# Expert products of a macaron block: native fp32 with the weights stationary, in place of three split products

## What was changed

Gate and up become native fp32 products with the roles exchanged: the expert's weights are stationary, in pieces of 128 columns, and the turned x is moving. Gate and up then come out already turned (512 features in four pieces on the partitions, tokens along the columns), so hact is what `down` needs as its stationary side, and `turn_h`, `hT_copy` and `hT` go. The stationary side is read from fixed places: `w_now` has three slots of one expert's gate and up weights; ACT (`gate_weights`) and DVE (`up_weights`) copy the tile's expert into a slot two tiles ahead, each reading the expert's number into registers of its own. The split of weights and of x goes with all its helpers. x has two banks and three slots, hact three slots.

At the start, SP loads constants before x, and loads `w_down` in halves, the first after the stores of xn, the second after the first gather. ACT normalises all four groups. `keep_clock` calls take the place of `split_weights`; one of 6 matmuls at the end of the Mamba layer goes. In `statistics` the two one-source operations become two-source ones with constants in SBUF. HEAD and TAIL become 6 and 3.

```diff
-HEAD, TAIL = 7, 2
+HEAD, TAIL = 6, 3
-TURN_AHEAD, TURN_H_AFTER, DOWN_AFTER = 2, 1, 2
+TURN_AHEAD, DOWN_AFTER = 2, 2
+X_SLOTS, W_SLOTS, H_SLOTS = 3, 3, 3
-X_BANK, GATE_BANK, UP_BANK, HT_BANK, RESULT_BANK = 0, (1, 3), (2, 6), 7, (4, 5)
+X_BANK, GATE_BANK, UP_BANK, RESULT_BANK = (0, 7), (1, 3), (2, 6), (4, 5)
-        w_hi = sb("w_hi", [P, E, GU], F32R)
-        w_lo = sb("w_lo", [P, E, GU], F32R)
+        w_gate_up = sb("w_gate_up", [P, E, GU])
+        w_now = sb("w_now", [P, W_SLOTS, GU])
...
 SP
+            def load_down(experts):
+                sp.dma_start(w_down[:, experts, :], experts_in[:, experts, GU:WCOLS]).then_inc(down_loaded, 16)
                 if l == 0:
+                    load_down(slice(0, E // 2))
                     sp.wait_ge(gathered[0], 16)
-                    sp.dma_start(w_down[:], experts_in[:, :, GU:WCOLS]).then_inc(down_loaded, 16)
+                    load_down(slice(E // 2, E))
...
 POOL
-            pool.tensor_scalar(minus_ident[:], ident, -1.0, None, ALU.mult).then_inc(minus_ident_ready, 1)
-            rsqrt(0, 0, 2)
-            mean_shift(0, 0)
-            normalise(0, 1)
-            rsqrt(0, 2, 2)
-            normalise(0, 2)
-            normalise(0, 3)
+            for g in range(0, GROUPS, 2):
+                rsqrt(0, g, 2)
+                mean_shift(0, g, 2)
...
 ACT
+                def gate_weights(t, slot):
+                    at = act.snap(act_expert[slot % UNROLL], min_val=0, max_val=E - 1) * GU
+                    if past(t0 + t - W_SLOTS + 1):
+                        act.wait_ge(gate_done, t0 + t - W_SLOTS + 1)
+                    act.wait_ge(w_loaded, 16 * E)
+                    nc.scalar.copy(w_now[:, slot % W_SLOTS, 0:F], flat_gate_up[:, bass.ds(at, F)]).then_inc(w_gate_ready, 1)
                 def step(i, slot, rounds):
+                    if within(i + TURN_AHEAD + 1):
+                        read_expert(i + TURN_AHEAD + 1, slot + TURN_AHEAD + 1)
                     act_gelu(i, slot)
-                    if past(i - TURN_H_AFTER + 1):
-                        hT_copy(i - TURN_H_AFTER, slot - TURN_H_AFTER)
                     if within(i + TURN_AHEAD):
-                        x_hi(i + TURN_AHEAD, slot + TURN_AHEAD)
+                        gate_weights(i + TURN_AHEAD, slot + TURN_AHEAD)
+                        x_copy(i + TURN_AHEAD, slot + TURN_AHEAD)
...
 PE
-                def split_product(acc, slot, expert, first):
-                    hi, lo = (w[:, bass.ds(expert + first, F)] for w in (flat_hi, flat_lo))
-                    pe.matmul(acc, xT_hi[:, slot % 3, :], hi, start=True, stop=False)
-                    pe.matmul(acc, xT_hi[:, slot % 3, :], lo, start=False, stop=False)
-                    return pe.matmul(acc, xT_lo[:, slot % 3, :], hi, start=False, stop=True)
+                def through_w(bank, slot, first):
+                    for f in range(FC):
+                        m = pe.matmul(ps[:, bank, f * P:(f + 1) * P],
+                                      w_now[:, slot % W_SLOTS, first + f * P:first + (f + 1) * P],
+                                      xT[:, slot % X_SLOTS, :], start=True, stop=True)
+                    return m
                 def gate(t, slot):
                     pe.wait_ge(xT_ready, t0 + t + 1)
+                    pe.wait_ge(w_gate_ready, t0 + t + 1)
...
                 def step(i, slot, rounds):
                     up(i, slot)
-                    if past(i - TURN_H_AFTER + 1):
-                        turn_h(i - TURN_H_AFTER, slot - TURN_H_AFTER)
                     if within(i + TURN_AHEAD):
                         turn_x(i + TURN_AHEAD, slot + TURN_AHEAD, rounds(TURN_AHEAD))
...
                 keep_clock(4, Y_BANK[1])
                 turn_group(2, 0)
                 logits(1, 0)
-                keep_clock(6, Y_BANK[1])
                 turn_group(2, 1)
...
             keep_clock(4, START_BANK)
-            split_weights(1)
             pe.wait_ge(consts_rest_s, 16)
+            keep_clock(6, START_BANK)
             prefix(0)
-            split_weights(2)
-            split_weights(3)
+            keep_clock(10)
             onehot(0)
-            split_weights(4)
...
 DVE, statistics
                 if negate:
-                    dve.tensor_scalar(neg_mean[:, grp(g)], mv[:, grp(g), 0], -1.0, None, ALU.mult)
-                dve.tensor_scalar(var[:, grp(g)], mv[:, grp(g), 1], EPS, None, ALU.add).then_inc(ready_sem, 1)
+                    dve.tensor_tensor(neg_mean[:, grp(g)], mv[:, grp(g), 0], neg_one[:, grp(g)], ALU.mult)
+                dve.tensor_tensor(var[:, grp(g)], mv[:, grp(g), 1], eps[:, grp(g)], ALU.add).then_inc(ready_sem, 1)
 DVE, route
-                if l == 0:
-                    lo_part(0, slice(0, GU), 2)
-                else:
+                if l:
                     input_statistics(3, True)
 DVE, ffn
+                def up_weights(t, slot):
+                    at = dve.snap(dve_expert[slot % UNROLL], min_val=0, max_val=E - 1) * GU
+                    if past(t0 + t - W_SLOTS + 1):
+                        dve.wait_ge(up_done, t0 + t - W_SLOTS + 1)
+                    dve.wait_ge(w_loaded, 16 * E)
+                    dve.tensor_copy(w_now[:, slot % W_SLOTS, F:GU], flat_gate_up[:, bass.ds(at + F, F)]).then_inc(w_up_ready, 1)
                 def step(i, slot, rounds):
+                    if within(i + TURN_AHEAD + 1):
+                        read_expert(i + TURN_AHEAD + 1, slot + TURN_AHEAD + 1)
                     h_act(i, slot)
-                    if within(i + TURN_AHEAD):
-                        x_lo(i + TURN_AHEAD, slot + TURN_AHEAD)
                     if past(i - DOWN_AFTER + 1):
                         y_copy(i - DOWN_AFTER, slot - DOWN_AFTER, rounds(-DOWN_AFTER))
+                    if within(i + TURN_AHEAD):
+                        up_weights(i + TURN_AHEAD, slot + TURN_AHEAD)
```

More of the change, by code:

```diff
@@ L714, in mamba @@
                         decay(GROUPS - 1, n + 1)
[L716 to L723 removed]
+            act_expert = [act.alloc_register(f"act_expert_{r}") for r in range(UNROLL)]
             act.wait_ge(gate_centred, 1)
@@ L881, in turn_h @@
                             pe.wait_ge(hact_done, 2 * (t0 + t) + f // 2 + 1)
-                        m = pe.transpose(ps[:, HT_BANK, f * P:(f + 1) * P], hact[:, slot % 2, f * P:(f + 1) * P], ident)
-                    m.then_inc(h_turned, 1)
-                def down(t, slot):
-                    expert = weights_at(slot, FC * D)
-                    pe.wait_ge(hT_ready, t0 + t + 1)
-                    if past(t0 + t - 1):
-                        pe.wait_ge(y_ready, t0 + t - 1)
-                    for f in range(FC):
-                        m = pe.matmul(ps[:, RESULT_BANK[slot % 2], 0:D], hT[:, slot % 3, f * P:(f + 1) * P],
+                        m = pe.matmul(ps[:, RESULT_BANK[slot % 2], 0:D], hact[:, slot % H_SLOTS, f * P:(f + 1) * P],
                                       flat_down[:, bass.ds(expert + f * D, D)], start=(f == 0), stop=(f == FC - 1))
```

183 lines of the change are left out of this document (63 added, 120 removed).

## The program it belongs to

```python
x = x + 0.5 * ffn(layernorm(x), gate_w, gate_up_w, down_w)
x = x + mamba(layernorm(x), ...)
x = x + 0.5 * ffn(layernorm(x), gate_w, gate_up_w, down_w)

def ffn(x, gate_w, gate_up_w, down_w):        # 8 experts, 2 per row, F = 512
    probs = softmax(x @ gate_w.T)
    topw, sel = top_k(probs, 2); topw = topw / sum(topw)
    gu = einsum('th,efh->etf', x, gate_up_w)  # 2 F = 1024 columns per expert
    gate, up = gu[..., :F], gu[..., F:]
    expert_out = einsum('etf,ehf->eth', up * gelu(gate), down_w)
    return einsum('eth,te->th', expert_out, combine)   # combine: topw at sel
```

## Baseline

| | |
|---|---|
| median of 3 runs | 467.99 us (467.0 to 468.95) |
| the profiled execution | 467.3 us, span 465.5 us |
| busy, share of the span | PE 89%, PEld 63%, DVE 63%, ACT 55%, POOL 61% |
| first expert phase, first gather to last put | 27.7 to 151.5 us |
| second expert phase, the same | 331.0 to 449.4 us |
| mean granted TensorE clock | 0.942 |

### Profiler output for the unedited kernel

How to read it: one execution, slowest core, us unless ns; L and a number is a source line. 1 busy time by engine, 2 the same in 40 slices (tenths; PEclk the granted TensorE clock), 3 DMA queues, 4 the chain that set the end, 5 groups by cost and what they waited for, 6 DMA issues and landing times. The chain is left out here.

```text
span 465.5 us, 8761 instructions
## 1 busy us (share of the span) xinstructions
PE 412.2 (89%) x2164; PEld 292.6 (63%) x2165; DVE 293.2 (63%) x758; ACT 254.2 (55%) x580; POOL 286.2 (61%) x270
## 2 busy tenths in 40 slices
PE   8968999999998499898989979998899999999940
PEld 6537888888887244444334333474488888888830
DVE  4953444444444594999999999997544444444416
ACT  4753554444455537686686766556345544555414
POOL 4955777777634124569688697773477757775330
PEclk9886999999999599899999999998799999999975
DMA  7735111111200500000000000001121111111015
GB/s 265 281 97 201 47 46 43 46 45 43 43 20 12 180 0 1 1 0 0 1 1 0 0 0 0 1 2 68 46 53 49 45 37 47 46 46 32 27 44 228
DMA packets 11241, 25.00 MB, mean 54 GB/s; under 512 B 3405, under 2 KB 3668, under 8 KB 11216
## 3 DMA queue, kind: packets, MB, share of 16 engines
q1 hardware_dynamic: 6224, 15.38, 9.0%
q0 software_dynamic: 4992, 9.32, 7.4%
HBM read 17.34 MB, written 8.26 MB: 55 GB/s over the span
## 5 line engine op out<-in xcount | busy, mean ns | idle before, releaser
L1249 DVE TENSOR_TENSOR hidden<-ps,hidden 128x256 f32<-128x256 f32 x156 | 58.9, 419 | 91.3 <-ACT hidden L582 71.4
L429 POOL DMA_INDIRECT expert_rows<-ysb,put_i x78 | 78.6, 1007 | 50.9 <-DVE ysb L1257 32.5
L421 POOL DMA_INDIRECT xg<-xn_rows,get_i x78 | 80.0, 1026 | 43.4 <-issue 30.3
L481 POOL TENSOR_TENSOR shared<-ring_space,shared 128x512 f32<-128x512 f32 x64 | 81.9, 1290 | 32.8 <-DVE ring_space L1344 27.7
L582 ACT ACTIVATE hidden<-ps 128x256 f32<-128x256 f32 x156 | 51.4, 382 | 75.2 <-PE ps L863 75.2
L891 PE MATMUL ps<-w_down,hT 128*128 x624 | 82.4, 275 | 0.0
L1002 PE MATMUL ps<-shared,consts 128*128 128x512 f32 x128 | 69.4, 623 | 8.3 <-POOL shared L481 7.6
L891 PEld LDWEIGHTS ps<-w_down,hT 128*128 128x128 f32 x624 | 75.8, 192 | 0.1
L861 PE MATMUL ps<-w_hi,xT_hi 128*128 x156 | 69.9, 448 | 1.9 <-DVE xT_lo L1240 1.6
L589 ACT COPY hT<-ps 128x512 f32<-128x512 f32 x78 | 45.7, 586 | 35.8 <-PE ps L882 35.8
L862 PE MATMUL ps<-w_lo,xT_hi 128*128 x156 | 62.8, 402 | 0.0
(11 more groups left out here) (153 smaller groups left out, 588.5 us busy)
## 6 DMA issues: line engine op xcount, KB each, us to landing
w_lo<-in_experts SPq DMA_DIRECT2D x8, 512.0 KB, 9.4
ring_space<-expert_rows SPq DMA_DIRECT2D x6, 512.0 KB, 5.0
xn_rows<-xn SPq DMA_DIRECT2D x8, 256.0 KB, 2.4
w_down<-in_experts SPq DMA_DIRECT2D x1, 2048.0 KB, 10.0
xg<-xn_rows,get_i POOLq DMA_INDIRECT x78, 2.7
expert_rows<-ysb,put_i POOLq DMA_INDIRECT x78, 2.3
x<-in_x_rows SPq DMA_DIRECT2D x4, 256.0 KB, 3.7
gate<-expert_rows SPq DMA_DIRECT2D x2, 512.0 KB, 6.8
```

What stands on the lines that cost most here:

```text
L421: pool.indirect_dma_start(out=xg[:, r, :], out_offset=None, in_=xn_dram[l], in_offset=bass.IndirectOffsetOnAxis(ap=get_i[:, t:t + 1].bitca ...
L429: pool.indirect_dma_start(out=y_dram[l], in_=ysb[:, t % RING, :], in_offset=None, out_offset=bass.IndirectOffsetOnAxis(ap=put_i[:, t:t + 1 ...
L481: pool.tensor_tensor(hc[:, n % 4, :], hs[:, n % 4, :], c_row[:, n % 4, :], ALU.mult).then_inc(hc_ready, 1)
L1249: dve.tensor_tensor(hact[:, slot % 2, half], ps[:, UP_BANK[slot % 2], half], gelu[:, slot % 2, half], ALU.mult).then_inc(hact_done, 1)
```

## A guess before measuring

PE's own work per tile, plus what stands between the phases, was taken as the bound. Savings of 4.7 (tiles), 2.9 (start), 0.3 (second phase) and 1.1 (scan end) sum to 9.0 us: about 459 us, 8-in-10 range 454.5 to 466.

## On the chip

The edit saved 1.3% of the run time.

The changed kernel takes 462.19 us as the median of 4 runs (459.64 to 462.56), the kernel before beside it 467.55 (467.0 to 468.95, 4 runs): ratio 0.9869, 95% interval 0.9827 to 0.9912. It is faster, by 5.4 us in the medians and 6.1 by the ratio, where 9.0 were summed up. Run again in a later series it took 460.2 (458.97 to 462.25, 6 runs) beside 466.61. The profiled execution shown here took 462.56 with a span of 460.8, against 467.3 and 465.5.

The account below looks back on a forecast made before the run.

Parts of the forecast that it names:

- The period: Mid-phase, gate to gate: PE's time per tile falls from 2.84 to 2.78 us, saving 4.7 us over 78 tiles.
- The rival of 0.120 per record: Gate and up on PE: 16 records at 0.120 lose 0.08 us per tile; 470 us in all, chance 0.07.
- Copies: Per-tile weight copies on ACT (0.65 us) and DVE (0.68 us) are hidden and cost PE nothing.
- POOL beside DVE's copy: Expert phases: DVE's copy costs POOL 0.2 us per tile (ends 0 and 0.80), POOL needing 2.85; the lag is hidden.
- The third rival: Expert phases: DVE's copy costs POOL 0.80 us per tile, making POOL the bound; slower, 472.5 us, chance 0.08.
- Cover of 12.6 us: Expert phases: gets go out six tiles ahead, so POOL may lag 12.6 us without holding PE.
- Start: First phase: gather 0 at 25.6, gate 0 at 29.3, turn for gather 2 at 33.5; 2.9 us saved, ends 2.1 and 6.
- same crowding: First phase: if the w_down load crowds gather 2 as before, its turn comes at 34.3.
- the first rival: First phase: the clock holds at the start, 3 us more gained; 456 us, chance 0.12.
- End of the scan: Before the second phase: removing six clock-keeping matmuls from the chain saves 1.1 us, ends 0 and 1.3.
- DVE's hold: End of the scan: DVE's 0.95 us hold at 309.48 may go too, with nothing counted for it.
- The second rival: Start not won, gathers landing late, or second phase at 1.2 GHz for some us; 462.5 us, chance 0.13.

Follow-up runs that it names:

- warm: Changed kernel with more clock-keeping matmuls (20 instead of 10 behind each prefix sum, 12 instead of 4 before the first gather lands): 460.67 us, ratio 0.986.
- no_fill: Changed kernel without per-tile weight copies; three slots filled once serve all tiles: 459.71 us, ratio 0.9859.
- up_twice: Changed kernel with DVE's per-tile copy of the up weights made twice, the second into a buffer nobody reads: 460.0 us, ratio 0.987.
- six_products: Changed kernel with three instead of four products each for gate and up, leaving out a quarter of the hidden values: 434.05 us, ratio 0.9308.
- pool_norm: Changed kernel with the normalising of groups 1 to 3 given back to POOL: 463.12 us, ratio 0.9922.
- keep_back: Changed kernel with the six clock-keeping matmuls at the end of the scan put back: 460.29 us, ratio 0.9873.
- down_whole: Changed kernel with the w_down load undivided and behind the first gather, as before the change: 461.5 us, ratio 0.9887.
- after: Profiled execution of the changed kernel itself: 462.56 us, span 460.8.
- after_again: The changed kernel itself, unchanged, run and profiled again in a later series: 460.2 us, ratio 0.9858.
- before_no_keep: The kernel before the change with only the six clock-keeping matmuls at the end of the scan removed: 466.97 us, ratio 1.0003.
- down_first: Changed kernel with the second half of w_down sent right behind the first half instead of behind the first gather: 458.63 us, ratio 0.984.
- before: Profiled execution of the kernel without the change: 467.3 us, span 465.5.

## Afterwards

### Why the prediction was right, and where its sizes were off

It named the direction and the mechanism, and 462.19 lies in the range of 454.5 to 466; the point, 459, is 2 to 3 us low. By its steps:

- **The period.** 2.78 predicted, 2.79 measured, records at 0.111 (1.95 for 16, whose modelled last one is 0.28 long: (1.95 - 0.28)/15). Column G holds it together with the step from turn to gate: 118.42 to 115.68, 2.74 won, where 39 x 0.06 + 0.3 = 2.64 was predicted (of the 0.3 only 0.17 came: 1.07 to 0.90 from turn to gate). All changed kernels with eight products but warm have 115.55 to 115.68. This term is shown. The rival of 0.120 per record is out.
- **Copies.** Taken at no cost: shown by no_fill. DVE's copy was priced 0.68 and took 0.43 mostly, 0.68 at times.
- **POOL beside DVE's copy.** Taken at 0.2 a tile and hidden. It is 0.03, by the second copy of up_twice. The third rival (0.72 or more) is out by a factor of over 20. POOL's gets and puts rose from 1026 and 1007 ns to 1034 and 1015 as means. The Trainium skill (SBUF — State Buffer, "SBUF: two separate sides") lets such a copy shut GpSimd out for its whole length; a copy of 0.43 that runs wholly inside a put of 1.01 (the rows at 362.50) and a mean loss of 0.03 a tile don't agree with that for the gathers and scatters of this kernel.
- **Cover of 12.6 us.** Too large. In six_products it was 7.2 in the second phase where the same sum gives 9.9, and PE waited once it was used up. At the 0.03 a tile of the changed kernel it isn't called on, so that the error cost the forecast nothing; the third rival's threshold would have been lower. The prediction let the last ten puts win the lag back; at 0.31 a tile 1 us of it is left at the end.
- **Start.** Gather 0 at 25.6 and gate 0 at 29.3 were predicted; 25.53 and 29.33 came, and pool_norm shows the cause (0.2 us of it is that `picked` came earlier, 15.46 instead of 15.69). The turn for gather 2 was put at 33.5 and came at 34.66: the half load still crowds it, nearly as in the case "same crowding" (34.3). With the half elsewhere it does come at 33.3 to 34.0. To the end of the first phase the sum was 2.9 + 39 x 0.06 = 5.2; 151.51 became 146.52, 5.0 won. That these agree is partly luck: the turn for gather 2 came 1.8 us earlier, not 2.9, and from it to the last put it is 115.09 to 111.86, 3.2 instead of 2.2. The clock, at 0.50 behind that turn until about 42.7 before, is back at about 39.2 after. That is the first rival in part. In keep_back, no_fill, up_twice and down_whole the clock holds from about 36 on and the stretch takes 110.2 to 110.3, another 1.6 us; in after, after_again, pool_norm and warm, with a low stretch there, 111.9. The rival's price was 3.
- **End of the scan.** This step, "1.1 saved, ends 0 and 1.3", failed in the execution shown, and DVE's hold, which "may go too", stayed (1.11 us). From POOL's addition to the gather it is 1.45 us longer (column F), since the clock was at 0.50 over the logits. Where the clock holds it saves 0.9 to 1.3. Over 12 runs of before_no_keep the edit alone is worth 0, within 1.4 us. A saving on PE was priced as if it left the clock alone. The second rival spoke of less keeping of the clock, but put it in the second phase.
- **Between the marks, not in the sum at all.** Column D, the load of the result rows: 5.30 and 5.45 in the two profiles with the old expert phase, 5.8 to 7.2 in all others but down_first (5.13) and six_products (5.32). It is 1.2 us in the pair shown, 1.7 in after_again. SP issues it 1.24 to 1.27 behind the last put in both, so it is the transfer. Why isn't known, and was not tried. Column E, Mamba, whose code isn't touched: 0.5 and 1.4 us longer. In nine of the twelve profiles with the new expert phase a stretch of some 3 us at the low clock lies somewhere in it behind 200 us (before and before_no_keep have none there), as in after_again, then before:

```profile
212.00:216.00 4.00, 3.37 (x5) 1.82 (x6) 3.19 (x6) 1.69 (x4) 4.00 (x4) 0.58 0.00 0
```

```profile
212.00:216.00 4.00, 2.13 (x6) 0.98 (x6) 4.00 (x6) 3.20 (x6) 4.00 (x4) 1.00 0.00 0
```

But before_no_keep has 153.27 with no such stretch, and keep_back 153.82, so it isn't shown that this is what costs the time.

The books for the pair shown, from before to after: first phase -5.0, result rows +1.2, Mamba +0.5, end of scan +1.4, second phase -2.7, together -4.6 (span -4.7). For after_again: -5.0, +1.7, +1.4, -1.3, -2.7, together -5.9 (span -6.1). The prediction had -5.2, 0, 0, -1.1, -2.7.

So what is missing to the 9.0 stands between the marks, in the result rows, in Mamba and, in some executions, at the end of the scan. How much of it is the clock stays open. As a mean over the span it was 0.951 in 56 runs of the kernel before and 0.940 in 10 of the changed one, and within the 56 a line through clock and time gives 1.8 us for 0.01, so about 2 us for the difference. But that is a relation between runs of one kernel, and warm speaks against using it between kernels: its mean clock was 0.950 over 8 runs, and its time no better than at 0.941. A clock that is high where PE waits anyway raises the mean and wins nothing. That the fuller PE causes the lower clock is not shown either.

### What to carry to other kernels

Count records, not operand types: native fp32 with 128 columns costs two records of 0.111 us here, and the same product with the other side stationary needs no turn of its result. Here the period was predicted from rows to 0.01 us; what moved the total by up to 3 us was the clock between the stages, so remove or add clock-keeping work only on the strength of several profiles, and look first whether PE bounds the stretch in which it would hold the clock. Before a load is split, look where the transfer engines are idle: here moving half of one to such a place took 1.3 us from the wait, the split 0.5 to 0.75.

### What the runs showed of the hardware

- The granted clock falls in places that differ between executions of one kernel: after and after_again have 0.50 and 1.00 at 312 to 316 us. Keeping PE busy in gaps (warm) removed a low stretch from 22 to 32 us, in which PE mostly waited, left one of 3 us in the third tile, and won no time; in the second phase the low stretch moved from 325 to 329 us to 335 to 338.
- DVE's fp32 copy of 512 elements takes 0.43 us, or 0.68 in some tiles, even wholly inside a put that takes 1.01; doubling it cost POOL's gathers and scatters 0.03 us per tile.
- Where POOL computes, the two engines do get in each other's way: a DVE operation of 4 elements per partition took 1.11 us beside POOL's addition of 1.27 (after), 0.16 by itself. POOL's normalising beside DVE's index work goes with about 0.6 us more for DVE in pool_norm, and with none for DVE but 2 us more for POOL in the kernel before (where DVE has a subtraction of 1.22 besides).
